# Attention with three score tiles per group and the sums of the softmax added by transfers, on eight cores

**Trace summary.** How to read it: one execution, slowest core, us unless ns; L and a number is a source line. 1 busy time by engine, 2 the same in 40 slices (tenths; PEclk the granted TensorE clock), 3 DMA queues, 4 the chain that set the end, 5 groups by cost and what they waited for, 6 DMA issues and landing times.

```text
span 3803.9 us, 65768 instructions; the slowest of 8 cores (3780.2 to 3803.9 us)
## 1 busy us (share of the span) xinstructions
PE 3754.0 (99%) x25800; PEld 1597.7 (42%) x25800; DVE 2116.8 (56%) x2605; ACT 1599.0 (42%) x1972; POOL 50.8 (1%) x100
## 2 busy tenths in 40 slices
PE   7999999999999999999999999999989999999999
PEld 3444454444333333333333333333334444444444
DVE  6564464443688888888888888888722101011110
ACT  3323333332566666666666666666401303021120
POOL 0000000000000000000000000000000000000000
PEclk9899999999999999999999999999999999999999
DMA  6554343434302011020202102020153001010000
GB/s 174 145 150 144 121 117 108 128 117 131 101 29 84 29 46 45 24 84 29 75 22 80 33 22 77 29 82 19 34 176 122 1 34 34 23 45 12 34 1 34
DMA packets 116413, 265.56 MB, mean 70 GB/s; under 512 B 6928, under 2 KB 72592, under 8 KB 110736
## 3 DMA queue, kind: packets, MB, share of 16 engines
q1 hardware_dynamic: 102288, 211.01, 17.6%
q0 software_dynamic: 13824, 50.34, 4.7%
HBM read 181.63 MB, written 79.69 MB: 69 GB/s over the span
## 4 chain that ended last, share of the span: by engine, by line
PE 97%; DVE 1%; DMA 1%; SPq 0%; issue 0%; ACT 0%; DVEq 0%; ACTq 0%
PE ps_wa L502 11%; PE ps_wb L502 11%; PE ps_wa L538 10%; PE ps_wc L552 10%; PE ps_av L552 10%; PE ps_wb L538 9%; PE ps_wa L615 6%; PE ps_wc L630 6%; PE ps_wb L615 6%; PE ps_x L562 4%; PE ps_wc L562 3%; PE ps_av L630 3%; PE ps_x L630 3%; PE ps_wa L600 2%; PE ps_wb L600 2%; PE ps_wc L482 1%
## 5 line engine op out<-in xcount | busy, mean ns | idle before, releaser
L799 DVE SCALAR_TENSOR_TENSOR alo<-a 128x1024 bf16<-128x1024 f32 x1024 | 1206.4, 1219 | 297.9 <-ACT a L964 297.0
L964 ACT ACTIVATE a<-ps_wa,consts 128x1024 f32<-128x1024 f32 x512 | 570.1, 1114 | 590.4 <-PE ps_wa L538 589.3
L964 ACT ACTIVATE a<-ps_wb,consts 128x1024 f32<-128x1024 f32 x512 | 567.0, 1107 | 0.2 <-PE ps_wb L538 0.2
L986 ACT ACTIVATE hh_sb<-ps_wa,b1cs 128x512 bf16<-128x512 f32 x64 | 44.0, 687 | 638.0 <-PE ps_wa L615 638.0
L834 DVE SCALAR_TENSOR_TENSOR hl_sb<-h32b,hh_sb 128x512 bf16<-128x512 f32 x128 | 88.7, 693 | 358.0 <-ACT h32b L988 358.0
L552 PE MATMUL ps_av<-a,vph 128*64 128x512 bf16 x1024 | 206.3, 400 | 0.9 <-DVE alo L799 0.9
L552 PE MATMUL ps_wc<-a,vph 128*64 128x512 bf16 x1024 | 206.6, 401 | 0.0
L538 PE MATMUL ps_wa<-qph,kth 64*128 64x512 f16 x1024 | 200.2, 388 | 1.9 <-ACT a L964 1.4
L552 PE MATMUL ps_wc<-a,vpl 128*64 128x512 bf16 x1024 | 199.4, 387 | 0.0
L552 PE MATMUL ps_av<-a,vpl 128*64 128x512 bf16 x1024 | 199.3, 387 | 0.0
L502 PE MATMUL ps_wa<-wkvh,xth 128*128 128x512 bf16 x512 | 197.7, 386 | 0.1
(11 more groups left out here) (158 smaller groups left out, 6176.6 us busy)
## 6 DMA issues: line engine op xcount, KB each, us to landing
xnat<-x_all POOLq DMA_DIRECT2D x32, 512.0 KB, 5.8
wt<-W1T POOLq DMA_DIRECT2D x32, 512.0 KB, 6.4
wt<-W2T POOLq DMA_DIRECT2D x32, 512.0 KB, 5.9
wt<-W1T SPq DMA_DIRECT2D x8, 2048.0 KB, 15.4
wt<-W2T SPq DMA_DIRECT2D x32, 512.0 KB, 3.6
wst<-w_qkv SPq DMA_DIRECT2D x12, 1024.0 KB, 8.5
kscr_hi<-stg_h SPq DMA_DIRECT2D x16, 512.0 KB, 3.3
kscr_lo<-stg_l SPq DMA_DIRECT2D x16, 512.0 KB, 5.2
```

The source lines that it names most:

```text
L799: e.scalar_tensor_tensor(out=alo[T % 6][:], in0=a32[T % 6][:], scalar=1.0 / HALF_UP, in1=a32[T % 6][:].bitcast(BF16)[:, 1:2048:2], op0=ALU ...
L964: e.activation(out=a32[T % 6][:], in_=ps_s[T % 2][:], func=AF.Exp, scale=1.0 / (QKS * QKS), bias=exp_bias).then_inc(s_exp, 1)
L986: e.activation(out=hh_sb[:, ft * CH:(ft + 1) * CH], in_=hslots[ft % 4], func=AF.Relu, bias=b1c[:, ft:ft + 1])
```

**Timings so far.**

| | before |
|---|---|
| median of 3 runs | 3793.9 us |
| lowest, highest run | 3791.15, 4008.27 us |
| profiled execution, time | 3805.75 us |
| its span, slowest core (5) | 3803.9 us |
| spans of the eight cores | 3780.2 to 3803.9 us |
| TensorE busy | 3754.0 us (99%) |
| VectorE busy | 2116.8 us (56%) |
| ScalarE busy | 1599.0 us (42%) |
| HBM read, written | 181.63, 79.69 MB |
| chain of work that ended last | 97% TensorE |

**Task.**

```python
xn = _layernorm(x)
q, k, v = split_heads(xn @ w_qkv)                 # 16 heads of 64
qn, kn = q / |q|, k / |k|
attn = softmax(einsum('bhid,bhjd->bhij', qn, kn) * scale, axis=-1)
att  = einsum('bhij,bhjd->bhid', attn, v) -> (b, n, 1024) @ w_out + b_out
ff   = relu(xn @ quantize(W1).T + b1) @ quantize(W2).T + b2
return x + att + ff
```

**Change tried.** TensorE takes three tiles per group instead of two (11 groups in a unit, the last of two tiles), with three score buffers of two PSUM banks each. Values and sums of a unit have one bank each instead of two. Sums are run after groups 1, 3, 5, 7, 9 and 10 of a unit. k and v of a pair are held once, and each quarter is reloaded for the next pair once the last unit has passed it; q is loaded per unit. These loads move from SyncE's queue to GpSimd's. The freed memory holds nine buffers of exponentials instead of six. The float32 matmul at the end of a unit is gone: four transfers copy the sums with high and low halves swapped, and VectorE adds the two. The pieces of VectorE's and ScalarE's unit-end work and the quantisation stand at other tiles. `wo_h` and half of `wo_l` are loaded in the last pair, the quantised W1 only at tile 4 of the projection.

```diff
-    kth, ktl, vph, vpl, qph, qpl = [[rb.take(f"{nm}0", [128, w], dt)] for nm, w, dt in (
-        ("kth", N, F16), ("ktl", N, F16), ("vph", 32 * 128, BF16), ("vpl", 32 * 128, BF16),
-        ("qph", NQ, F16), ("qpl", NQ, F16))]
-    for bufs, nm, w, dt in ((kth, "kth", N, F16), (ktl, "ktl", N, F16), (vph, "vph", 32 * 128, BF16),
-                            (vpl, "vpl", 32 * 128, BF16), (qph, "qph", NQ, F16), (qpl, "qpl", NQ, F16)):
-        bufs.append(rb.take(f"{nm}1", [128, w], dt))
-    a32 = [rb.take(f"a32_{i}", [128, 1024], F32) for i in range(6)]
-    alo = [rb.take(f"alo{i}", [128, 1024], BF16) for i in range(6)]
+    kth, ktl = [rb.take(nm, [128, N], F16) for nm in ("kth", "ktl")]
+    vph, vpl = [rb.take(nm, [128, 32 * 128], BF16) for nm in ("vph", "vpl")]
+    qph = [rb.take(f"qph{i}", [128, 512], F16) for i in range(2)]
+    qpl = [rb.take(f"qpl{i}", [128, 512], F16) for i in range(2)]
+    wo_h = rb.take("wo_h", [128, 8 * D], BF16)
+    wo_l0 = rb.take("wo_l0", [128, 8 * 512], BF16)
     av_sb = rb.take("av_sb", [128, 512], F32)
     den_sb = rb.take("den_sb", [128, 512], F32)
+    den_sw = rb.take("den_sw", [128, 512], F32)
+    a32 = [rb.take(f"a32_{i}", [128, 1024], F32) for i in range(NA)]
+    alo = [rb.take(f"alo{i}", [128, 1024], BF16) for i in range(NA)]
...
+    TGROUPS = [list(range(32 * u + k, 32 * u + min(k + 3, 32))) for u in range(NU) for k in range(0, 32, 3)]
+    ps_s = [ps_wa, ps_wb, ps_wc]
+    ps_den = ps_x
...
-    for j, kt0 in enumerate((17, 25)):
+    for j, kt0 in enumerate((1, 19)):
...
+    def kv_piece(p, i):
+
+        c = slice(1024 * i, 1024 * i + 1024)
+        return [(dst[:, c], scr[p][:, c]) for dst, scr in ((kth, kscr_hi), (ktl, kscr_lo), (vph, vscr_hi), (vpl, vscr_lo))]
+
+    def q_quarter(u):
+        c = slice(512 * (u % 4), 512 * (u % 4) + 512)
+        return [(dst[u % 2][:], scr[u // 4][:, c]) for dst, scr in ((qph, qscr_hi), (qpl, qscr_lo))]
...
-        def load_pair(p):
-            b = p % 2
-            if p == 0:
-
-                for i in range(3):
-                    e.wait_ge(d_stg[i], 32 * len(range(i, len(GROUPS) - 2, 3)))
-                e.wait_ge(t_mm, step0[OC])
-                e.wait_ge(d_wost, 32 * 4)
-            elif p == 1:
-                e.wait_ge(t_mm, NS)
-                for i in range(3):
-                    e.wait_ge(d_stg[i], 32 * len(range(i, len(GROUPS), 3)))
-            else:
-                e.wait_ge(t_av, 128 * (p - 1))
-            for dst, scr in ((kth[b], kscr_hi), (qph[b], qscr_hi), (qpl[b], qscr_lo), (ktl[b], kscr_lo),
...
+            if p == HH // 2 - 1:
+                for i in range(3):
+                    e.wait_ge(d_stg[i], 32 * len(range(i, len(GROUPS), 3)))
+                e.dma_start(out=a8(wo_h), in_=r3(woscr[0])).then_inc(d_wo, 16)
+                e.dma_start(out=a8(wo_l[0]), in_=r3(woscr[1][:, :, 0:512])).then_inc(d_wo, 16)
...
+        e.wait_ge(t_s, NT)
+        e.dma_start(out=a8(wo_l[1]), in_=r3(woscr[1][:, :, 512:1024])).then_inc(d_wo1, 16)
         e.wait_ge(t_av, NT)
-        e.wait_ge(t_tail, NU)
-        e.wait_ge(v_at, NU)
-        e.wait_ge(s_at, NU)
+        load_xo(0)
+        load_xo(1)
         load_cxn(0)
-        e.wait_ge(d_q2st, 16 * 40)
-        e.dma_start(out=a8(wq1r), in_=wq1s).then_inc(d_w1, 16)
         load_cxn(1)
         for t in range(NZ):
+            if t == 4:
+                e.wait_ge(v_at, NU)
+                e.wait_ge(d_q2st, 16 * 40)
+                e.dma_start(out=a8(wq1r), in_=wq1s).then_inc(d_w1, 16)
...
-            if T % 128 == 0:
-                e.wait_ge(d_kqv[b], 96 * (p // 2 + 1))
+            if kt == 0:
+                e.wait_ge(d_q[u % 2], 32 * (u // 2 + 1))
+            if qc == 0 and kt % 8 == 0:
+                e.wait_ge(d_kv[kt // 8], 64 * (p + 1))
             if T == 0:
                 e.wait_ge(v_vl, V_BEFORE[NS])
                 e.wait_ge(v_kl, NQK)
                 e.wait_ge(v_gr, 6)
                 e.wait_ge(v_ones, 1)
-            if T >= 2:
-                e.wait_ge(s_exp, T - 1)
-            kc, qs = slice(kt * 128, (kt + 1) * 128), slice(qc * 512, (qc + 1) * 512)
-            for j, (kk, qq) in enumerate(((kth[b], qph[b]), (kth[b], qpl[b]), (ktl[b], qph[b]))):
+            if T >= 3:
+                e.wait_ge(s_exp, T - 2)
+            kc = slice(kt * 128, (kt + 1) * 128)
+            for j, (kk, qq) in enumerate(((kth, qph[u % 2]), (kth, qpl[u % 2]), (ktl, qph[u % 2]))):
                 for half in range(2):
                     rows = slice(64 * half, 64 * half + 64)
-                    mm = e.matmul(ps_s[T % 2][:, half * 512:(half + 1) * 512], kk[rows, kc], qq[rows, qs],
+                    mm = e.matmul(ps_s[T % 3][:, half * 512:(half + 1) * 512], kk[rows, kc], qq[rows, :],
                                   start=(j == 0), stop=(j == 2))
             mm.then_inc(t_s, 1)
...
         def values(T):
             u, kt = divmod(T, 32)
-            b = (u // 4) % 2
-            if kt == 0 and u >= 2:
-                e.wait_ge(s_av, u - 1)
+            if kt == 0 and u >= 1:
+                e.wait_ge(s_av, u)
             e.wait_ge(v_alo, T + 1)
-            for j, vv in enumerate((vph[b], vpl[b], vph[b])):
+            for j, vv in enumerate((vph, vpl, vph)):
                 for half in range(2):
                     rows = slice(64 * half, 64 * half + 64)
-                    aa = alo[T % 6][:, half * 512:(half + 1) * 512] if j == 2 else a_hi(T, half)
-                    e.matmul(ps_avs[u % 2][rows, :], vv[:, kt * 128 + 64 * half: kt * 128 + 64 * half + 64], aa,
+                    aa = alo[T % NA][:, half * 512:(half + 1) * 512] if j == 2 else a_hi(T, half)
+                    e.matmul(ps_av[rows, :], vv[:, kt * 128 + 64 * half: kt * 128 + 64 * half + 64], aa,
                              start=(kt == 0 and j == 0), stop=(kt == 31 and j == 2))
 
         def denominators(T):
             u, kt = divmod(T, 32)
-            if kt == 0 and u >= 2:
-                e.wait_ge(v_rden, 4 * (u - 1))
+            if kt == 0 and u >= 1:
+                e.wait_ge(s_den, u)
             for half in range(2):
-                for j, aa in enumerate((a_hi(T, half), alo[T % 6][:, half * 512:(half + 1) * 512])):
+                for j, aa in enumerate((a_hi(T, half), alo[T % NA][:, half * 512:(half + 1) * 512])):
                     r0 = 64 * half + 32 * j
-                    mm = e.matmul(ps_den[u % 2][r0:r0 + 32, :], ones32[:], aa, start=(kt == 0), stop=(kt == 31),
+                    mm = e.matmul(ps_den[r0:r0 + 32, :], ones32[:], aa, start=(kt == 0), stop=(kt == 31),
                                   tile_position=(0, r0))
             mm.then_inc(t_av, 1)
 
-        def den_rows(u):
-            e.wait_ge(s_den, u + 1)
-            e.matmul(ps_den[u % 2], den_sel, den_sb[:], start=True, stop=True).then_inc(t_tail, 1)
-
-        for T in range(0, NT + 2, 2):
-            if T < NT:
-                scores(T)
-                scores(T + 1)
-            if T >= 34 and (T - 2) % 32 == 0:
-                den_rows((T - 2) // 32 - 1)
-            if T >= 2:
-                values(T - 2)
-                values(T - 1)
-            if T >= 4 and T % 4 == 0:
-                for i in range(4):
-                    denominators(T - 4 + i)
+        summed = 0
+        for i in range(len(TGROUPS) + 1):
+            if i < len(TGROUPS):
+                for T in TGROUPS[i]:
+                    scores(T)
+            if i >= 1:
+                for T in TGROUPS[i - 1]:
+                    values(T)
+                if (i - 1) % 11 in (1, 3, 5, 7, 9, 10):
+                    for T in range(summed, TGROUPS[i - 1][-1] + 1):
+                        denominators(T)
+                    summed = TGROUPS[i - 1][-1] + 1
 
 
         e.wait_ge(v_at, NU - 1)
         e.wait_ge(d_wo, 32)
...
+        def den_sum(u):
+
+            e.wait_ge(d_sw, 64 * (u + 1))
+            e.tensor_add(out=den_sw[:], in0=den_sb[:], in1=den_sw[:]).then_inc(v_sum, 1)
+
         def rden_piece(u, j):
             if j == 0:
-                e.wait_ge(t_tail, u + 1)
+                e.wait_ge(v_sum, u + 1)
             cols = slice(128 * j, 128 * j + 128)
-            e.reciprocal(out=den_sb[:, cols], in_=ps_den[u % 2][:, cols]).then_inc(v_rden, 1)
+            e.reciprocal(out=den_sw[:, cols], in_=den_sw[:, cols]).then_inc(v_rden, 1)
 
         def product(u):
             e.wait_ge(v_rden, 4 * (u + 1))
             e.wait_ge(s_av, u + 1)
-            e.tensor_mul(out=av_sb[:], in0=av_sb[:], in1=den_sb[:]).then_inc(v_prod, 1)
+            e.tensor_mul(out=av_sb[:], in0=av_sb[:], in1=den_sw[:]).then_inc(v_prod, 1)
...
+                                   in1=a32[T % NA][:].bitcast(BF16)[:, 1:2048:2],
                                    op0=ALU.mult, op1=ALU.subtract).then_inc(v_alo, 1)
-            if u >= 1 and kt in (3, 5, 7, 9):
-                rden_piece(u - 1, (kt - 3) // 2)
-            if u >= 1 and kt == 11:
+            if u >= 1 and kt == 7:
```

(164 more changed lines are left out.)

9 lines of the change are left out of this document (removed).

**After the run.** Run time went down by 0.7%.

| | before | after |
|---|---|---|
| undisturbed runs | 3791.15 to 3798.96 us | 3757.14 to 3777.09 us |
| ratio after to before, 95% interval | | 0.993 (0.9902 to 0.9958) |
| profiled execution, its time | 3805.75 us | 3764.45 us |
| spans of the eight cores in it | 3780.2 to 3803.9 us | 3712.6 to 3762.9 us |
| attention, first scores to first matmul of the projection, core 0 | 1767.5 us | 1759.4 us |

The account below looks back on a forecast made before the run. The prediction took TensorE's own stream to bound attention. Gains of 50 us (switches), 35 us (float32 matmul) and 8 us (later W1 load), together 93, less 10 us of waits for swapped sums, gave 3794 - 93 + 10 = 3711 us, range 3690 to 3765.

Parts of the forecast that it names:

- The bound: In attention, TensorE's own stream alone sets the time, busy 100 of 100 us, as long as the other engines keep up.
- The gain in the stream: TensorE in attention: fewer switches between scores, values and sums save 50 us, dropping the float32 matmul of the sums 35 us.
- The late load of W1: Start of the projection: loading W1 later gives back about 8 of the 11 us in which TensorE idles.
- The pair boundaries: Seven in attention: swapped sums queue behind a 1 MB piece of k and v, costing 1 to 2 us each, about 10.
- The rival side: Attention: every swap late, VectorE stands at tile 7 of each unit, 160 us lost, 3861 us; chance 0.05 for over 2% slower.
- mild form: Attention: late swaps cost only 1 us per unit, giving 3743 us; within 2%, an outcome given 0.40 in all.

**Why the prediction was wrong.**

The prediction was 3711 us, 83 us less than before, in a range of 3690 to 3765, with a chance of 0.55 for over 2% faster and 0.40 for within 2%. The gain was about 27 us, 0.7%.

**The bound.** It said TensorE's own stream sets attention as long as the other engines keep up. That held away from the pair boundaries; there the condition failed.

**The gain in the stream.** It put 50 us on fewer switches between scores, values and sums, and 35 us on the float32 matmul that goes. A unit without a wait fell from 55.05 to 52.71 us, 2.34 x 32 = 75 us. The matmul's part is 55.05 - 54.0 = 1.05 us per unit, 34 us, where 54.0 is eight pairs of rounds of 6.75 us; the switches gave 1.29, 41 us. They were sized 20% too large: it took the loss of a round (0.24 us) and of a batch of sums (0.18) to stay as it was, but with paired starts 0.218 us apart a round of three tiles loses 0.25 and a batch of six 0.21, so part of the loss grows with the tiles. The Trainium skill, page TensorEngine Tiling (Array Packing), Key Properties, says that a change of the tiling mode drains the engine. The trace agrees in kind: scores start 0.22 us apart, and 0.31 us pass from the last scores to the first values; that this is the drain no run shows apart.

**The late load of W1.** It said 8 us back at the start of the projection. From that start to the end core 0 took 1070.1 us before and 1056.4 after: 13.7 us, and TensorE's wait of 11.3 us in it is gone, where the prediction had kept 3 of it.

These three sum to 89 us, against 93. They are seen when no transfer is waited for: without the reload of k and v the kernel took 3696 us, 92 less than the 3788 of the kernel before in the same series.

**The pair boundaries: the step that failed.** It allowed 1 to 2 us at each of the seven boundaries, about 10 us, for the swapped sums behind a 1 MB piece, and nothing for the weights that the moved quantisation wants at tile 1. The slowest core lost some 66 us of attention there (1759.4 us against 1693.6 without waits, an estimate carried back from two cores that waited 54.5 and 14.5 us; its seven boundary units were 67 us longer together). The main cause of the small gain: the reload of k and v, now in quarters and late in the last unit of a pair, meets the loads on SyncE's queue (2 MB of feed-forward weights at the first three boundaries, 512 KB of them behind 3 MB of output weights at the last), and VectorE, which works in order, waits for whichever of the two kinds of transfer it wants first. At the first boundary the weights took 20.9 us to land instead of 8.6, the swapped sums 15.2 instead of 1.9; VectorE stood 13.3 us, TensorE 12.3, and the unit took 66.7 us instead of 52.7. Removing the reload alone gave 3696 us, a ratio of 0.976 to the kernel before; no other single edit gave the whole gain back. Removing the feed-forward weights' loads instead gave 3735 and 3756 us: the swapped sums still took 10.3 us, VectorE waited 4 to 6 us for them at a boundary, and attention took 1713 us on the core that had taken 1759. By the same estimate, from one execution of each, about 20 of its 66 us are the reload's own and 46 the meeting's.

Two things were overlooked. The quantisation was moved from tile 17 to tile 1; the forecast has no term for it, though that took away the time in which a slow load could land. In the kernel before the same load took 21.4 us and was used 24.0 us after its issue; now it was wanted 13.7 us after it in a unit without a reload (issued at 1269.00 us, used at 1282.73), and 7.8 at the first boundary. There the load also left later: it is issued when the piece before is stored, and that store took 8.7 us instead of 2.6 (issued from 1143 to 1150 us on core 0):

```profile
wq1s<-wqt SPq DMA_DIRECT2D x1, 512.0 KB, 8.7
```

And the reload is slower than the old loads were. The old load moved 5 MB in about 21 us from first issue to last landing; a quarter of 1 MB takes about 14.

**Which wait is seen is not which is the cause.** With the quantisation alone put back to tile 17 the waits moved to the swapped sums (up to 18.3 us at one boundary), and the kernel was at 0.996 of before. With the last quarter alone put behind the swap, nobody waited for the sums and W1T was still waited for 33 us on core 0: 0.992, which with an interval of 0.981 to 1.002 can't be told from the 0.993 of the changed kernel. With both, 0.987 (0.976 to 0.998).

**The rival side.** The strongest way to end slower was, in the prediction, that every swap lands late and VectorE stands in all 32 units, with a mild form at 3743 us. Swaps were late 3 to 7 times per core, at pair boundaries, and not 32 times; the longer waits, up to 14.7 us, were for the weights, which the prediction didn't name. By the ratio the time is about 3767 us (0.993 x 3794), just above the upper end of the range, 3765, and the runs, 3757 to 3777 us, lie on both sides of that end; the spread of 50 us between cores, of which the slowest counts, was not in it.

**What to carry to other kernels.**

When a change moves an instruction of an in-order engine, compare how long before it its transfer is issued, and how long that transfer took in its worst place in the trace, not in the median. When a buffer is halved and reloaded in pieces, the transfers get shorter rows and a narrow time to run in: look at what else is in flight then. After one wait is removed, expect the next one on the same engine to show; take away the shared load once before mending waits one by one.

**What the runs showed of the hardware.**

- DMA engine time per MB: 48 us on SyncE's queue in the kernel before, whose k and v come in rows of 8 KB, and 47 in the changed kernel; 74 to 85 us for the reload in rows of 2 KB from ScalarE's queue, 72 to 94 us for GpSimd's whole queue with the reload in it. That the row length alone makes the difference is not shown: these transfers also ran at other times and beside others. The Trainium skill, page DMA: Bandwidth & Descriptors, section Issuing engines are not separate DMA queues, says that transfers of all issuing engines run on the same 16 DMA engines. The runs agree: reload and weights came from different queues and slowed each other, and from ScalarE's queue the W1T load at the boundary still took 15.7 us.
- A stand of TensorE of 12.3 us was followed by 3.4 us at a granted clock of 0.53 (1.2 GHz) and then 1.00. Between two cores, 1 us more of waiting in attention cost 1.21 us.
- Cores with the same program and load differ in how the same collision falls: at the first boundary TensorE stood 3.3 us on core 5, where W1T was issued at 1149.36 us and took 16.1, and 13.4 on core 1, where it was issued at 1152.67 and took 24.1. Over the cores attention took 1711.1 to 1759.4 us, where before it took 1765.9 to 1767.5.
